# A scan kernel: carries saved by transfers, gated rows copied by VectorE, a new order of the pieces

## The diff under test

The column of each scan that the next section starts from is copied by a transfer that the sync engine issues instead of by ScalarE, and each of four semaphores counts every fourth of these transfers. VectorE instead of ScalarE copies the transposed gated rows `ygT` out of their PSUM banks (not in the tail after the last section). The ring `h` has 12 slots of one scan instead of 8, the ring `ch` 4 slots of a pair instead of 6. The steps of the pieces in `PLAN` and `LAST_PLAN` are new.

```diff
--- before.py
+++ after.py
@@ -41,8 +41,9 @@
 FT = 4
 
 RD, LEAD = 8, 6
-RH = 8
-RC = 6
+RH = 12
+RC = 4
+RK = 4
 RB = 2
 LAG = 6
 HALF_SEC = SEC // 2
@@ -52,28 +53,28 @@
 
 
 PLAN = {
-    "xi": [0, 0, 1, 2, 2, 2, 2, 3, 3, 3, 4, 4, 5, 5, 5, 5], "skip": [5, 6, 7, 8], "x1T": [6, 9],
-    "ygT": [10, 11, 12, 13], "conv": [13, 14, 15, 15, 17, 17, 19, 19, 20, 20, 21, 22, 23, 23, 23, 25], "rt": [26],
-    "out": [27, 28, 28, 28, 29, 29, 30, 30, 32, 32, 33, 33, 35, 35, 35, 35], "cnt": [32],
-    "xp": [34, 35, 37, 37, 37, 38, 38, 38], "xpT": [40],
-    "z": [44, 45, 45, 45, 46, 46, 48, 48, 48, 48, 49, 50, 53, 54, 54, 54], "dxT": [56, 57, 58, 58], "xnT": [61, 62],
-    "take_xnT": [0, 0], "halo": [1], "take_xi": [1, 3, 7, 9], "take_x1T": [11, 11], "take_ygT": [12, 12, 13, 14],
-    "rstd1": [19], "norm": [20, 21, 22, 24], "silu": [26], "gate_exps": [32], "take_xp": [40],
-    "abs": [46, 47, 47, 48], "soft": [47, 47, 47, 50], "take_xpT": [43], "rstd2": [39], "x1": [54, 54, 58, 58],
-    "take_dxT": [59, 59, 60, 60], "gate": [5, 6, 6, 6], "stats1": [11, 12, 12, 14],
-    "tap": [18, 18, 20, 20, 24, 24, 26, 26], "choose": [27, 28, 28, 29], "place": [33, 33],
-    "residual": [29, 31, 34, 36], "delta": [51, 51, 52, 53], "take_z": [47, 51, 53, 55], "shift1": [17],
-    "gate_inputs": [29], "gates": [34], "dispatch": [34, 36, 36, 40, 40, 43, 50, 50], "dx": [49, 50, 50, 52],
-    "shift2": [50], "input": [46, 48, 48, 48],
+    "xi": [0, 0, 1, 2, 2, 2, 2, 3, 3, 4, 4, 4, 5, 5, 5, 5], "skip": [6, 6, 7, 8], "x1T": [6, 7],
+    "ygT": [11, 12, 13, 13], "conv": [13, 14, 15, 15, 17, 17, 18, 19, 20, 20, 20, 22, 23, 23, 23, 25], "rt": [25],
+    "out": [26, 28, 28, 29, 29, 29, 30, 30, 32, 32, 33, 33, 35, 35, 35, 35], "cnt": [32],
+    "xp": [34, 35, 36, 36, 37, 38, 38, 38], "xpT": [41],
+    "z": [44, 45, 45, 45, 46, 48, 48, 48, 48, 48, 49, 49, 53, 54, 54, 54], "dxT": [56, 56, 57, 57], "xnT": [60, 61],
+    "take_xnT": [0, 0], "halo": [1], "take_xi": [1, 3, 6, 6], "take_x1T": [9, 12], "take_ygT": [12, 12, 13, 14],
+    "rstd1": [14], "norm": [19, 21, 23, 23], "silu": [26], "gate_exps": [33], "take_xp": [39],
+    "abs": [45, 47, 47, 48], "soft": [47, 47, 48, 49], "take_xpT": [46], "rstd2": [37], "x1": [56, 57, 58, 58],
+    "take_dxT": [58, 58, 59, 59], "gate": [5, 6, 6, 7], "stats1": [6, 14, 14, 14],
+    "tap": [18, 20, 20, 20, 24, 24, 26, 26], "choose": [27, 28, 28, 29], "place": [33, 33],
+    "residual": [30, 31, 34, 36], "delta": [51, 51, 52, 54], "take_z": [48, 51, 53, 56], "shift1": [13],
+    "gate_inputs": [31], "gates": [34], "dispatch": [34, 36, 36, 40, 40, 43, 50, 50], "dx": [49, 50, 50, 52],
+    "shift2": [50], "input": [46, 47, 47, 47],
 }
 LAST_PLAN = {
-    "skip": [6, 6, 7, 7], "x1T": [0, 6], "ygT": [12, 12, 13, 15], "rt": [17], "cnt": [20],
-    "out": [18, 18, 21, 21, 21, 22, 22, 22, 24, 24, 25, 26, 26, 26, 30, 30], "x1T_b": [49, 49], "rt_b": [50],
-    "cnt_b": [58], "take_x1T": [6, 6], "take_ygT": [13, 15, 15, 20], "gate_exps": [19], "silu": [26], "rstd2": [33],
-    "x1": [45, 45, 46, 47], "take_x1T_b": [48, 48], "gate_exps_b": [52], "gate": [5, 5, 5, 6],
-    "choose": [18, 18, 18, 19], "place": [21, 21], "residual": [22, 23, 27, 31], "choose_b": [51, 52, 52, 54],
-    "place_b": [59, 59], "gate_inputs": [15], "gates": [21], "dispatch": [22, 22, 26, 26, 32, 36, 37, 38],
-    "shift2": [34], "gate_inputs_b": [51], "gates_b": [59], "dispatch_b": [61, 62, 63],
+    "skip": [5, 6, 7, 8], "x1T": [0, 6], "ygT": [12, 12, 15, 17], "rt": [17], "cnt": [20],
+    "out": [19, 19, 22, 22, 22, 23, 23, 23, 25, 25, 26, 27, 27, 27, 30, 31], "x1T_b": [49, 50], "rt_b": [50],
+    "cnt_b": [59], "take_x1T": [7, 7], "take_ygT": [13, 16, 17, 18], "gate_exps": [21], "silu": [26], "rstd2": [41],
+    "x1": [44, 45, 46, 47], "take_x1T_b": [49, 49], "gate_exps_b": [59], "gate": [5, 5, 5, 6],
+    "choose": [18, 18, 18, 19], "place": [22, 22], "residual": [23, 23, 28, 31], "choose_b": [51, 52, 55, 58],
+    "place_b": [60, 60], "gate_inputs": [17], "gates": [21], "dispatch": [21, 21, 25, 25, 29, 33, 33, 36],
+    "shift2": [38], "gate_inputs_b": [55], "gates_b": [60], "dispatch_b": [60, 60, 61],
 }
 
 
@@ -140,9 +141,14 @@
 UNIT = {name: n for n, name in enumerate(ORDER)}
 
 
+def is_saved(n):
+
+    return (n // NST) % PERB != PERB - 1
+
+
 def saved(n):
 
-    return sum(1 for m in range(n + 1) if (m // NST) % PERB != PERB - 1)
+    return sum(1 for m in range(n % RK, n + 1, RK) if is_saved(m))
 
 
 SAVED = [saved(n) for n in range(NSEC * NST)]
@@ -357,7 +363,7 @@
         u_done = sem("u_done")
         decay_done = sem("decay_done")
         scans = sem("scans")
-        carry_done = sem("carry_done")
+        carry_done = [sem(f"carry_done_{s}") for s in range(RK)]
         ch_done = sem("ch_done")
         y_done = sem("y_done")
         gated = sem("gated")
@@ -486,6 +492,14 @@
                 sp.wait_ge(dt_stored, 16 * f)
                 sp.dma_start(soft[:, DG - 1, 0:SEC], dt_rows[f, :].partition_broadcast(P)).then_inc(dt_in, 16)
 
+            def save_carry(n):
+
+                if is_saved(n):
+                    sp.wait_ge(scans, DG * (n + 1))
+                    first = DG * n % RH
+                    with nc.allow_non_contiguous_dma(reason="one number per scan"):
+                        sp.dma_start(carry[:, n % NST, :], h[:, first:first + DG, SEC - 1]).then_inc(carry_done[n % RK], 16)
+
             def load_x(s):
                 if s:
                     wait_filled(sp, "xnT", s - 1, KD - 1)
@@ -532,6 +546,8 @@
                     if c < LAST and 8 * j <= PLAN["take_xp"][0] < 8 * (j + 1):
                         wait_emptied(sp, "xp", f)
                         spread_dt(f)
+                    save_carry(NST * c + 2 * j)
+                    save_carry(NST * c + 2 * j + 1)
                     if 8 * c + RB + j < ALL // 8:
                         load_c(8 * c + RB + j)
                     if c == LAST and j == 0:
@@ -844,14 +860,6 @@
                 act.activation(uT[:, n % 2, i, :], source, ACT.Copy,
                                scale=bcT[:, c % 2, i, 1 + n % NST:2 + n % NST]).then_inc(uT_act, 1)
 
-            def save_carry(n):
-
-                if (n // NST) % PERB != PERB - 1:
-                    act.wait_ge(scans, DG * (n + 1))
-                    first = DG * n % RH
-                    act.activation(carry[:, n % NST, :], h[:, first:first + DG, SEC - 1], ACT.Copy)\
-                        .then_inc(carry_done, 1)
-
             def front_rstd(s):
                 act.wait_ge(mv1_done, QT * (s + 1))
                 act.activation(veps[:, :], mv[:, :, 1], ACT.Ln, bias=eps[:, 0:1]).then_inc(veps1_done, 1)
@@ -953,10 +961,6 @@
                 wait_filled(act, "dxT", f, i)
                 act.activation(dxT[f % 2][:, i, :], bank_of("dxT", f, i), ACT.Copy)\
                     .then_inc(emptied_by("dxT", f, i), 1)
-
-            def take_ygT(b, i):
-                wait_filled(act, "ygT", b, i)
-                act.activation(ygT[:, i, :], bank_of("ygT", b, i), ACT.Copy).then_inc(emptied_by("ygT", b, i), 1)
 
             def take_x1T(r, k):
                 wait_filled(act, "x1T", r, k)
@@ -1026,14 +1030,9 @@
                         make_uT(n + 1, 2)
                     if n + 1 < NST * NSEC and k % DG == 2 and not pool_makes(n + 1):
                         make_uT(n + 1, QT - 1)
-                    if n and k % DG == 2:
-                        save_carry(n - 1)
                     if r >= 0:
                         for j in due(c, k, "take_x1T"):
                             take_x1T(r, j)
-                    if b >= 0:
-                        for j in due(c, k, "take_ygT"):
-                            take_ygT(b, j)
                     if f < NSEC:
                         for j in due(c, k, "halo"):
                             take_halo(f)
@@ -1493,8 +1492,8 @@
                 c, n, g = k // STEPS, k // DG, k % DG
                 dve.wait_ge(decay_done, k + 1)
                 dve.wait_ge(u_done, k + 1)
-                if g == 0 and n >= 2:
-                    least(dve, carry_done, SAVED[n - 2])
+                if g == 0 and n >= RH // DG:
+                    least(dve, carry_done[(n - RH // DG) % RK], 16 * SAVED[n - RH // DG])
                 if k % 2 == 0:
                     least(dve, ch_done, (k - RH) // 2 + 1)
                 start = carry[:, n % NST, g:g + 1] if c % PERB else 0.0
@@ -1581,6 +1580,10 @@
                 dve.wait_ge(y_done, STEPS * (b + 1))
                 dve.wait_ge(z_done, b + 1)
                 dve.tensor_tensor(z[b % 2][:, i, :], y_ps[i], z[b % 2][:, i, :], ALU.mult).then_inc(gated, 1)
+
+            def take_ygT(b, i):
+                wait_filled(dve, "ygT", b, i)
+                dve.tensor_copy(ygT[:, i, :], bank_of("ygT", b, i)).then_inc(emptied_by("ygT", b, i), 1)
 
             def residual(b, i):
                 wait_filled(dve, "out", b, i)
@@ -1726,6 +1729,8 @@
                     if b >= 0:
```

(2 more changed lines are left out.)

## The computation

```python
xz = einsum("bld,pd->blp", layer_norm(x), in_proj_w)
xi, z = xz[..., :512], xz[..., 512:]
xc = silu(conv4(xi) + conv_b)                      # causal, per channel
xp = einsum("bli,pi->blp", xc, x_proj_w)           # dt, B (16), C (16)
delta = softplus(xp[..., :1] * dt_w + dt_b)
dA = exp(delta[..., None] * A)
dB = delta[..., None] * Bp[:, :, None, :] * xc[..., None]
h = dA_t * h + dB_t;  y_t = einsum("bdn,bn->bd", h, C_t)   # over 2048 steps
y = (y + xc * D_skip) * silu(z)
x = layer_norm(2 * x + einsum("bli,di->bld", y, out_proj_w))
# then: top 2 of 8 experts, capacity 640, gelu FFN, layer_norm
```

## The kernel as it stood

| | before |
|---|---|
| median of 3 runs, us | 1290.04 (1289.3 to 1292.7) |
| profiled execution: its time, us / its span, us | 1291.73 / 1290.0 |
| TensorE busy (matmul) | 1170.5 us, 91% |
| ScalarE busy | 936.1 us, 73% |
| VectorE busy | 883.3 us, 68% |
| GpSimd busy | 876.8 us, 68% |
| TensorE's granted clock, mean | 0.97 |
| chain that ended last, by engine | PE 56%, ACT 19%, DVE 9%, POOL 6%, issue 6%, DMA 2% |

### Profiler output for the unedited kernel

The page is one execution under the profiler, slowest core; times in us unless marked ns, Lnnn a source line. Parts: engine busy times, 40 slices in busy tenths (PEclk is TensorE's granted clock), DMA queues, the critical chain, the costliest instruction groups (busy, mean ns, idle before and its releaser), DMA issues.

```text
span 1290.0 us, 20484 instructions
## 1 busy us (share of the span) xinstructions
PE 1170.5 (91%) x7518; PEld 1003.4 (78%) x7518; DVE 883.3 (68%) x1272; ACT 936.1 (73%) x1597; POOL 876.8 (68%) x574
## 2 busy tenths in 40 slices
PE   8988898889979889997988899788889999999995
PEld 6777797788869778976977797678778888887774
DVE  4796798879888988988898888988861111111333
ACT  5899999999899989989998988999921111111350
POOL 1497877877897799889779978998953222211265
PEclk9998999999989999999999999999999999999988
DMA  3143120131213012111211210133302432333761
GB/s 87 51 147 111 45 70 34 42 94 39 67 42 95 40 65 84 51 51 44 83 43 64 69 34 37 48 116 117 105 26 82 106 81 53 71 102 102 233 163 53
DMA packets 62561, 98.19 MB, mean 76 GB/s; under 512 B 9751, under 2 KB 47788, under 8 KB 62334
## 3 DMA queue, kind: packets, MB, share of 16 engines
q1 hardware_dynamic: 51406, 79.13, 18.9%
q0 software_dynamic: 10512, 16.44, 5.6%
q10 hardware_dynamic: 544, 1.31, 0.3%
HBM read 74.13 MB, written 28.30 MB: 79 GB/s over the span
## 4 chain that ended last, share of the span: by engine, by line
PE 56%; ACT 19%; DVE 9%; POOL 6%; issue 6%; DMA 2%; POOLq 0%; DVEq 0%; ACTq 0%; SPq 0%
PE banks L1149 11%; PE banks L1474 9%; PE banks L1486 9%; PE banks L1160 8%; DVE h L1501 7%; ACT decay L827 6%; ACT uT L844 5%; PE banks L1193 4%; PE banks L1263 3%; POOL ch L651 2%; PE banks L1207 2%; PE banks L1172 2%; PE banks L1217 2%; ACT delta L936 1%; ACT xi L941 1%
## 5 line engine op out<-in xcount | busy, mean ns | idle before, releaser
L651 POOL TENSOR_TENSOR ch<-h,c_bc 128x1024 f32<-128x1024 f32 x255 | 601.9, 2374 | 106.8 <-DVE h L1501 91.9
L1501 DVE TENSOR_TENSOR_SCAN h<-decay,carry,banks 128x512 f32<-128x512 f32 x384 | 473.9, 1264 | 71.5 <-PE banks L1149 41.3
L1149 PE MATMUL banks<-ident,uT 128*128 128x128 f32 x2048 | 326.9, 284 | 73.3 <-DVE h L1501 31.1
L827 ACT ACTIVATE decay<-delta,nega 128x512 f32<-128x512 f32 x512 | 359.4, 713 | 30.4 <-DVE h L1501 27.9
L1149 PEld LDWEIGHTS banks<-ident,uT 128*128 128x128 f32 x2048 | 245.6, 145 | 138.0 <-DVE h L1501 70.5
L1160 PE MATMUL banks<-ident,ch 128*128 128x128 f32 x2048 | 313.1, 279 | 1.7 <-POOL ch L651 1.7
L1160 PEld LDWEIGHTS banks<-ident,ch 128*128 128x128 f32 x2048 | 248.1, 145 | 2.4 <-POOL ch L651 2.4
L1122 ACT ACTIVATE hid<-banks,b_sb 128x640 f32<-128x640 f32 x64 | 50.8, 793 | 203.2 <-PE banks L1474 203.2
L1501 DVE TENSOR_TENSOR_SCAN h<-decay,banks 128x512 f32<-128x512 f32 x128 | 150.5, 1206 | 33.0 <-PE banks L1149 28.7
L741 POOL DMA_INDIRECT y_rows<-eo_w,gidx x35 | 54.4, 1553 | 173.6 <-DVE eo_w L1820 163.7
L844 ACT ACTIVATE uT<-dxT_odd,bcT 128x512 f32<-128x512 f32 x232 | 158.5, 710 | 0.0
(11 more groups left out here) (198 smaller groups left out, 1548.5 us busy)
## 6 DMA issues: line engine op xcount, KB each, us to landing
c_bc<-c_rows SPq DMA_DIRECT2D x64, 512.0 KB, 3.8
w_even<-in_w_dram SPq DMA_DIRECT2D x8, 1024.0 KB, 7.0
w_odd<-in_w_dram SPq DMA_DIRECT2D x8, 1024.0 KB, 7.3
slot_rows<-rows POOLq DMA_DIRECT2D x1, 5160.0 KB, 26.1
xg<-slot_rows SPq DMA_DIRECT2D x7, 645.0 KB, 4.2
x_in<-in_x_dram SPq DMA_DIRECT2D x8, 512.0 KB, 6.5
xb<-in_x_dram SPq DMA_DIRECT2D x8, 512.0 KB, 7.9
y_rows<-rows SPq DMA_DIRECT2D x8, 512.0 KB, 6.3
```

The source lines that it names most:

```text
L651: pool.tensor_tensor(ch[:, j % RC, :, :], h[:, k % RH:k % RH + 2, :], c_bc[:, q % RB, n % 2:n % 2 + 1, :].to_broadcast([P, 2, SEC]), ALU.m ...
L827: act.activation(decay[:, k % RD, :], delta[:, c % 2, g, :], ACT.Exp, scale=nega[:, n % NST, g:g + 1]).then_inc(decay_done, 1)
L1149: mm = pe.transpose(u_ps[k % 2][:, tcol(i)], uT[:, n % 2, i, g * P:(g + 1) * P], ident[:, :])
L1501: dve.tensor_tensor_scan(h[:, k % RH, :], decay[:, k % RD, :], u_ps[k % 2], start, ALU.mult, ALU.add).then_inc(scans, 1)
```

## Measured

The kernel now needs 2.2% more time.

| | before | after |
|---|---|---|
| median, us | 1289.72 | 1319.69 (1317.81 to 1323.29, 4 runs) |
| ratio to before | | 1.0225, 95% interval 1.0208 to 1.0243 |
| profiled execution: its time / its span, us | 1291.73 / 1290.0 | 1320.61 / 1318.6 |
| TensorE's granted clock, mean | 0.97 | 0.97 |
| start of the last of the 512 scans, us | 942.1 | 967.1 |

The account below looks back on a forecast made before the run. In the scan stage no engine alone was taken as the bound, TensorE being busy over 90% of it. Sum: 1290 - 12 (ScalarE) + 5 (VectorE) - 2 (rings and steps) = 1281 us, between 1266 and 1294 us.

Parts of the forecast that it names:

- The rings and the new steps give 2 us: Scan stage: longer scan ring and shorter product ring loosen one wait and tighten another; with the new steps, 2 us less.
- A quarter of VectorE's 19 us of copies is on the path, 5 us: Scan stage: 28 row copies added to VectorE at 0.67 us each, 19 us; a quarter on the path gives 5 us back.
- A third of ScalarE's 35 us is on the path, 12 us: Scan stage: carry columns and transposed gated rows leave ScalarE, about 35 us in all; a third on the path, 12 us less.
- That a piece counts only in the stretch where its engine is late: Scan stage: no engine alone is the bound; ScalarE or VectorE work is worth something only where that engine is late.
- The transfers hide, but for a fraction of a microsecond a section: Carries: scans are held only eight steps after the save, about 14 us, so transfers hide except around the time steps' spreading.
- The price read from the one transfer at the start: Carry by transfer: one transfer of 512 single numbers took 2.3 us on the queue and landed after 4.4 us.
- The strongest way to a slower time is the queue that holds the carries back: Six sections: carries queue behind the spread row, scans wait some 2 us each; 1307 us at worst, 1297 likelier; slower overall 0.17.
- Its other half, VectorE's copies whole on the path: Same slower case: VectorE's 19 us of copies fall whole on the path while ScalarE's saving does not.

## Review

### Why the prediction was wrong

It said 1281 us, 12 us saved on ScalarE, 5 us lost on VectorE and 2 us gained by rings and steps. Measured were 1319.7 us, by the ratio of 1.0225 29 us more than before. The main cause is the new order of the pieces, 18 us; the second is VectorE's copies, 13 us when moved alone; the transfers and rings alone gave 3 us back.

- **The rings and the new steps give 2 us.** This step failed worst. It was an estimate with no row behind it. With all steps put back and everything else kept, the kernel took 1301.5 us, so the steps cost 1.4%, 18 us; the new steps alone, on the kernel before, took 1315.0 us. Where the 18 us lie is shown in part. ScalarE is sent for the inverse root of the front norm at step 14 while VectorE has the last sums at step 15, and for that of the back norm at 37, the very step of VectorE's last sums. ScalarE stood still for 28.2 and 19.2 us in the trace, with GpSimd behind it for 14.5 us, and with the four norm steps alone put back 8 us returned. But the standing still is not shown to be their price: steps 8 to 16, with the longer wait, took 14.2 us either way, and steps 32 to 40, with the other, 15.9 us either way where TensorE's granted clock was 1.00; of the 6.0 us that came back in the six full sections from the second on, 4.1 us lie in three passes through steps 32 to 40 at a clock of 0.90 to 0.92. What lowered the clock there stays open. The last section's plan put back too gave 5 us more, and the traces have them in that section and behind it. The last 5 us stay open: the traces put them at steps 32 to 48, and putting back the step at which ScalarE takes the projection removed a wait of 20 us and no time at all.
- **A quarter of VectorE's 19 us of copies is on the path, 5 us.** The copies' duration was right (672 ns, 28 of them), their share of the path was not, and this term was mis-sized: 13 us for 5. With only the copies moved, the kernel took 1304.4 us, 1.0% or 13 us more. They fall on steps 8 to 16, where in the fourth section VectorE was busy for 11.4 of 12.6 us before; afterwards it was busy 13.8 of 14.9 us, and the stretch grew by just what VectorE's busy time grew. With 448 of 512 columns left out of most copies, which cut them from 0.67 to 0.20 us, 6 us returned, and this stretch fell to 13.1 us. Of the other 7 us 3 lie in the second section, whose copies stayed full, and 2 in the last, which did not recover; why not is open. The prediction took a share for the whole stage where the diff said at which steps the copies stand.
- **A third of ScalarE's 35 us is on the path, 12 us.** The 35 us are right as a sum of durations, but ScalarE's busy time fell by 28 us only, since its instructions overlap at the ends (a decay of 0.71 us starts at 536.35 us and the next instruction at 536.97). The carry columns by transfer, with the rings, gave 3 us (ratio 0.9974), all that is left of that term in any run: ScalarE is the late engine at steps 48 to 64, busy for 31.7 of 31.8 us, and only a quarter of the columns is kept there. The row copies left ScalarE at steps 12 to 14, where TensorE, not ScalarE, was busy all the time; what that alone gave was not measured. That a piece counts only in the stretch where its engine is late was said in the prediction's first paragraph; the sum then used an average.
- **The transfers hide, but for a fraction of a microsecond a section.** This held. They took 0.6 us on the queue and landed after 2.0 us in the median, and VectorE waited 0.2 us for them in all. The price read from the one transfer at the start, 2.3 and 4.4 us, was too high by a factor of two and more.
- **The strongest way to a slower time is the queue that holds the carries back.** It did not happen. Its other half, VectorE's copies whole on the path, did by two thirds, 13 of 19 us. The sum of this case was also wrong: with the 19 us whole on the path, as it says, it is 1290 + 12 + 19 = 1321 us and not 1307. That this lies near the measured time is luck, since its 12 us were to come from the queue and the new order was not in it.

That ScalarE waits where it could work is seen in the timeline of the changed kernel: at 536.97 us it made scaled rows, then nothing for 5.5 us until the root, although the next decay behind the root in its program needed only a scan that ended at 538.5 us. It goes through its program in order; the Trainium skill, PSUM — Partial Sum Buffer, Engine vs sequencer instructions, calls the queues of ScalarE, VectorE and GpSimd strict FIFO, and the trace agrees. But a wait is no price. When 47 us of such waits were taken away 8 us came back, and ScalarE's waits for the scans and the projection grew by 35 us; when another 20 us were taken away nothing came back, and 16 us of waits for scans and for a transfer came up in their place.

### What to carry to other kernels

When a diff moves pieces between in-order engines, put a consumer's step some way behind its producer's: one that stands at the producer's step or before it stops its engine, and all that is queued behind. Then don't take that wait for the price: look at how long the same steps take with it and without it, section by section and at the same granted clock. Price moved work in the very steps where it lands, by how much of that stretch its new engine is already busy, and not by a share of the stage. And keep an assignment apart from a new order when measuring: here one part gained 3 us and was hidden under two that lost 18 and 13 us.

### What the runs showed of the hardware

- A transfer of 512 single numbers from one on-chip tile to another took 0.6 us on the sync engine's queue and 2.0 us to land, in the median of the change's trace and of the one with transfers and rings alone; the slowest landed after 14.7 and 15.6 us. The same count of single numbers from DRAM in the busy start of the kernel took 2.3 us on the queue and 4.4 us to land.
- These transfers raised the packets of the kernel from 62561 to 113249 and the DMA engines' share of its main queue from 18.9% to 20.3%, and the kernel with them and the rings alone was still 0.26% faster.
- The costs do not add: the new steps cost 23 us on the kernel before and 18 us on the one with copies and transfers, and the copies with the transfers 11 us at the old steps and 6 us at the new ones (1.0225 - 1.0178).
- TensorE's clock and time: the same eight steps with TensorE busy nearly throughout took 15.9 us at a granted clock of 1.00, and 17.0 us in the section in which a part of them ran at half clock, 1.2 GHz, and brought the mean to 0.92.
